# Moving the next exponential and the level pass in the last stage of a token tower

**Profile.** The page is one execution under the profiler, slowest core; times in us unless marked ns, Lnnn a source line. Parts: engine busy times, 40 slices in busy tenths (PEclk is TensorE's granted clock), DMA queues, the critical chain, the costliest instruction groups (busy, mean ns, idle before and its releaser), DMA issues.

```text
span 13702.8 us, 137773 instructions
## 1 busy us (share of the span) xinstructions
PE 9409.6 (69%) x37421; PEld 4950.2 (36%) x38012; DVE 9239.2 (67%) x23139; ACT 6625.3 (48%) x13997; POOL 7008.5 (51%) x5868
## 2 busy tenths in 40 slices
PE   1557455545554656368888888888888888888887
PEld 0334122212223213224444444444444444444444
DVE  3331888888884884677666676767666676767661
ACT  0111333333331002156666666666666666666664
POOL 3000466656660000067666676666666666666662
PEclk9655677777775777589999999999999999999996
DMA  1000222222220000012121222122121212121210
GB/s 25 1 15 2 79 105 105 106 90 105 105 99 4 13 12 8 16 51 61 51 59 50 59 55 55 53 55 55 52 55 52 60 50 59 52 54 52 58 53 21
DMA packets 538566, 723.03 MB, mean 53 GB/s; under 512 B 412866, under 2 KB 420593, under 8 KB 503386
## 3 DMA queue, kind: packets, MB, share of 16 engines
q1 hardware_dynamic: 369418, 376.55, 8.9%
q0 software_dynamic: 168448, 338.54, 8.7%
HBM read 697.87 MB, written 8.42 MB: 52 GB/s over the span
## 4 chain that ended last, share of the span: by engine, by line
PE 28%; ACT 14%; DVE 7%; issue 5%; DVEq 2%; POOL 1%; another core or an unknown queue 0%; ACTq 0%; DMA 0%; POOLq 0%
PE l3m_O L2356 6%; ACT l3m_spread L2482 5%; PE l3m_S L2339 5%; PE l3m_DX L2378 4%; ACT l3m_V L2524 3%; PE l3m_acc L2388 3%; PE l3m_T L2346 3%; ACT l3m_prob L2511 2%; PE l3m_S L2378 2%; PE l3m_DX L2379 1%; PE l3m_T L2306 1%; ACT l3m_W L2528 1%; POOL l3m_got L2281 1%; DVEq L2664 1%; PE l3m_T L2324 1%
## 5 line engine op out<-in xcount | busy, mean ns | idle before, releaser
L2281 POOL DMA_INDIRECT l3m_got<-in_l_table,l3m_row x5120 | 5057.4, 988 | 2597.8 <-issue 1529.1
L2482 ACT ACTIVATE l3m_spread<-l3m_got,l3m_weight 128x128 f32<-128x128 f32 x5120 | 1927.7, 494 | 45.9 <-issue 35.8
L2388 PE MATMUL l3m_acc<-l3m_W,l3m_values 128*128 128x512 f32 x3072 | 1690.1, 632 | 215.7 <-ACT l3m_W L2528 192.9
L1262 POOL TENSOR_TENSOR m_mul<-m_st,m_wide_c 128x2048 f32<-128x2048 f32 x256 | 1157.2, 4520 | 149.9 <-DVE m_st L1415 143.7
L2757 DVE SCALAR_TENSOR_TENSOR tower_h<-l3m_O,l3m_pinv,tower_h 128x64 f32<-128x64 f32 x512 | 145.2, 284 | 1409.3 <-PE l3m_O L2356 1392.1
L1295 PE MATMUL m_W<-m_mul,tower_ident 128*128 128x512 f32 (+1 forms) x1536 | 837.8, 667 | 206.5 <-POOL m_mul L1262 205.7
L2520 ACT ACTIVATE l3m_probT<-l3m_T 128x512 f32<-128x512 f32 (+3 forms) x1280 | 679.9, 531 | 567.9 <-PE l3m_T L2346 560.6
L2528 ACT ACTIVATE l3m_W<-l3m_DX 128x512 f32<-128x512 f32 x971 | 579.8, 597 | 646.3 <-PE l3m_DX L2379 637.2
L1308 PE MATMUL m_W<-m_split,l1a_sel 128*128 128x512 bf16 x968 | 356.2, 452 | 777.8 <-DVE m_st L1415 758.5
L2356 PEld LDWEIGHTS l3m_O<-l3m_vo_g,l3m_probT 128*128 128x128 f32 x5440 | 743.6, 201 | 242.6 <-ACT l3m_probT L2520 171.3
L2356 PE MATMUL l3m_O<-l3m_vo_g,l3m_probT 128*128 128x64 f32 x5440 | 764.3, 282 | 59.9 <-ACT l3m_probT L2520 58.9
(11 more groups left out here) (695 smaller groups left out, 19781.2 us busy)
## 6 DMA issues: line engine op xcount, KB each, us to landing
m_wide_c<-l1a_c SPq DMA_DIRECT2D x256, 1024.0 KB, 4.6
l3m_got<-in_l_table,l3m_row POOLq DMA_INDIRECT x5120
l3m_values<-in_l_table SPq DMA_DIRECT2D x288, 256.0 KB
l0i_img<-in_l_x SPq DMA_DIRECT2D x4, 1024.0 KB, 8.1
l2r_x<-l2a_hT SPq DMA_DIRECT2D x8, 512.0 KB, 5.5
qp_inw<-in_q_inw SPq DMA_DIRECT2D x1, 2336.0 KB, 7.8
l_kept<-l0t_xt,l0t_row POOLq DMA_INDIRECT x128, 2.2
l1a_c<-m_mul SPq DMA_DIRECT2D x16, 128.0 KB, 2.6
```

The costliest lines, as they stand in the source:

```text
L1262: pool.tensor_tensor(mul[:, k % 2], st[:, k % 2], wide_c[:, k % CRING], ALU.mult).then_inc(multiplied, 1)
L2281: pool.indirect_dma_start(got[:, unit % GOT, j, :], None, table, bass.IndirectOffsetOnAxis(ap=row[:, unit // QUAD % RING, unit % QUAD, j:j ...
L2388: pe.matmul(acc[:], values[:, tile, :], W[:], start=(tile == 0), stop=(tile == TILES - 1)).then_inc(blended, 1)
L2482: copy = act.activation(spread[:, unit % 2, :, j], got[:, unit % GOT, j, :], ACT.Copy, scale=weight[:, g % RING, t, j:j + 1])
```

**Timings so far.**

| | before |
|---|---|
| median of the runs | 13709.36 us |
| the profiled execution's own time | 13704.53 us |
| its span | 13702.8 us |
| TensorE matmul busy, whole span | 9409.6 us (69%) |
| VectorE busy | 9239.2 us (67%) |
| ScalarE busy | 6625.3 us (48%) |
| GpSimd busy | 7008.5 us (51%) |

**Computes.**

```python
# x: (4, 2048, 64), 8 heads, 4096 keys and values of a head
kv_scores, indices = _pk(x, Wq_pk, pk_keys)     # two top 16 of 64, top 16 of their pairs, softmax
k = einsum('bnhk,bnhkd->bnhd', kv_scores, keys_table[ind])
v = einsum('bnhk,bnhkd->bnhd', kv_scores, values_table[ind])
sim = where(causal, einsum('bihd,bjhd->bhij', q, k), neg)
out = einsum('bhij,bjhd->bhid', softmax(sim), v)
return out @ Wo
```

**Modification.** ScalarE's `attend` of the next tile moves from the start of that tile's sub-step into the last turn of the sub-step in front, behind the last `grow` (the exponential `W`) and ahead of the extra copy, the weighing of gathered rows and the next lift. On TensorE the level pass of a piece now always stands in front of the blend of the preceding piece; before, it did so only where the two pieces use different banks.

```diff
             def onward(k):
-                if other(k):
-                    level(k)
+                level(k)
                 if k >= 1:
                     blend(k - 1)
-                if not other(k):
-                    level(k)
...
             for s in range(STEPS):
                 n, todo = tile_at(s), pieces(s)
                 mine, share = copies(s), -(-COPIES // 4)
-                if n is not None:
-                    attend(n)
+                coming = tile_at(s + 1)
                 if todo:
                     lift(todo[0])
                 part_up(mine[0:share])
+                if coming is not None and turns(s) == 0:
+                    attend(coming)
                 for c in range(turns(s)):
                     if c < chunks(s):
                         take_flip(n, c)
                     if c < len(todo):
                         grow(todo[c])
+                    if coming is not None and c == turns(s) - 1:
+                        attend(coming)
                     for use in extras(s)[c:c + 1]:
                         take_extra(use, (s + 2 - QUAD * LAG) // QUAD % 2)
                     part_up(mine[(c + 1) * share:(c + 2) * share])
```

**Effect.** Run time went down by 1.6%.

| | before | after |
|---|---|---|
| median | 13709.36 us | 13498.92 us (13486.88 to 13502.46, 4 runs) |
| beside it on the same chips | 13716.21 us | ratio 0.984, 95% interval 0.9825 to 0.9856 |
| profiled execution, own span | 13702.8 us | 13500.7 us |
| TensorE's mean granted clock | 0.845 | 0.846 |
| last stage (from 5700 us): scores wait for the exponential | 474.2 us, 388 times | 252.4 us, 205 times |

The kernel is 217 us faster (13716.21 - 13498.92), 1.6%, inside the forecast range and 89 us short of its middle. The stretch up to 5800 us holds the same work in both (VectorE busy for 3905 us before and 3903 us after), and the first instruction of the last stage starts at 5808.7 us before and at 5813.2 us after, so the whole difference comes from the last stage.

A forecast was written before the change was run, and what follows sets the result against it. The prediction took TensorE, busiest but unsaturated, to lose its time in hand-overs with ScalarE in the last stage. Terms: 350 - 100 + 50 = 300 us gained, forecast 13410 us, range 13240 to 13600.

The forecast's parts named there:

- Which wait bounds the stage: Last stage, TensorE: busiest but not saturated, loses hand-overs with ScalarE; largest for its matmuls, scores waiting for the exponential, 439.7 us.
- How much of that wait goes: Scores' wait for the exponential on TensorE: 350 us of 439.7 us gained by starting the exponential right behind the last W.
- 100 us as given back to the late maximum: ScalarE's wait for the row maximum, 129.1 us, grows by about 100 us where VectorE decodes or ranks.
- The reason given: VectorE waits 1255.2 us for the mixing products, so most row maxima are early and don't forbid the exponential's earlier start.
- The extra copy behind the exponential: ScalarE's extra copy comes 1.5 us later, mostly under the scores (1.98 us).
- The level pass, 50 us: TensorE's level pass ahead of the blend: lift starts about 1 us earlier, shortening the 363.8 us wait for V; 50 us counted.
- The way to the slower side: ScalarE stands before VectorE's late maximum, other work behind it, losing more than 439.7 us: 13800 us; chance of slower 0.11.

**Why the prediction was right, and where it was too large.**

**The main cause.** The scores of the next tile no longer wait for the exponential as often: it starts right behind the sub-step's last W and runs while TensorE does the level pass and the blend. TensorE's wait there fell from 474.2 to 252.4 us in the whole last stage, and the kernel from 13716 to 13499 us, ratio 0.984 (0.9825 to 0.9856). With the exponential's move alone, and the level pass left as it was, it took 13519 us, so the move is 197 of the 217 us.

**Which wait bounds the stage: right.** TensorE was said to lose its time in hand-overs with ScalarE, the wait for the exponential first. The wait fell by 222 us, the time by 217 us. That the two are so near is partly chance, since other waits moved too.

**How much of that wait goes: over-sized.** I took 350 us of the 439.7 us that the scores waited between 6500 and 13600 us as gained, and 100 us as given back to the late maximum, 250 us net; in a stretch as long the wait fell by 197 us, and the move alone brought 197 us of time. The 350 us is the term that was too large. In the whole last stage, 157.3 of the 474.2 us stood behind a late maximum before the change already, where an earlier place in ScalarE's list gives nothing, and after it this part is 226.4 us; the other part fell from 316.9 to 26.0 us. The reason given, that VectorE waits 1255 us for the mixing products and most maxima are therefore early, is true of most (in the kernel before, 76 of 512 exponentials waited for theirs), but an engine's idle time doesn't keep its next result from being late. Where VectorE decodes (77 times) it waited 398 us for mixing products before the change, and decoded only then, so that the idle time and the late maximum stand in the same sub-step. All late maxima stand behind ranking or decoding, and the worst behind the wait for a quad's last blend as well, in one place 10 us long. ScalarE's wait for the maximum rose by 113 us (141.1 to 253.6), close to the 100 us foreseen; what was missed is that a late maximum keeps TensorE's wait too. With VectorE's maximum moved ahead of the wait for the last blend, the sum of the gathered rows and the second half of decode or rank, the scores' wait fell to 39.6 us and the time to 13355 us: this shows that what was left of the wait was the late maximum and not ScalarE's order. The exponential ahead of W, with the maximum left late, gave 13628 us.

**The extra copy behind the exponential costs little: right.** Its delay of 1.5 us was said to lie mostly under the scores. With the exponential placed behind that copy instead of ahead of it the kernel took 13511 us, the same within the interval.

**The level pass, 50 us: right in size alone, too large beside the other part.** The level pass in front of the blend was to let the lift start sooner. Alone it brought 65 us (13652 us). Beside the exponential's move it brought 20 us, and in a kernel in which the maximum too comes early and the exponential stands ahead of W 11 us; neither of these two can be told from nothing. In one long sub-step, with the level pass alone, it shortens the time from one piece's cross to the next from 3.84 to 3.25 us. I added the two terms as if they were apart, but together they give 45 us less than the sum of the two alone. Why they overlap was only argued, from ScalarE's one list in which lift, copies and exponential stand; no run settles it.

**The way to the slower side,** ScalarE standing before a late maximum with all else behind it, is real: it waited 253.6 us there. But it never outweighed the gain: even with the exponential one place further ahead, where that wait is 367.2 us, the kernel took 13628 us against 13716. The Trainium skill says in "PSUM — Partial Sum Buffer", section "Engine vs sequencer instructions", that the queues of ScalarE and VectorE are strictly first in, first out. The trace agrees: no copy or lift that was ready overtook the exponential in its idle 4.91 us. The level pass of the next piece had ended at 9233.91 us, and its lift, behind the exponential in the list, started at 9240.75.

**The open end.** A version that beats both kernels came out of it: the changed kernel with the next tile's maximum moved forward on VectorE as above, 13349 and 13355 us in two runs, and with the exponential ahead of W too, 13325 and 13328 us. What limits it now isn't settled. The largest wait of TensorE's matmuls in it is that of the cross for the lift, 470 us in the first of the two and 463 us in the second, where it was 369.5 us in the changed kernel. The rise lies where ScalarE can't weigh further gathered rows before VectorE, with the maximum now in front, has summed the last ones: TensorE's waits right behind such places rose from 34.0 to 136.6 us. Whether another order of VectorE's list gets this back was not run.

**What to carry to other kernels.**

When one engine waits for another's late instruction, moving that instruction forward gains only up to the moment at which its own input is ready, so follow the chain one link further (here to VectorE's maximum) before giving the whole wait to the gain. The sum of an engine's idle time doesn't show that its results are early: look at the sub-steps in which it has most to do, and count how much of the wait already stands behind a late input. In lists that each engine runs in order, place what another engine waits for ahead of work that nobody waits for yet, on every engine of the chain; here the second move, on VectorE, was worth another 144 us.

**What the runs showed of the hardware.**

A long wait of TensorE can cost more than its length. In a wait of 5.03 us in which its matmuls stood idle, for an exponential whose row maximum was late, the granted clock fell. These are the windows of the changed kernel around that wait: stretch, its length, busy time of each engine with its instructions, then the granted clock as the third number from the end.

```profile
9232.00:9235.50 3.50, 2.61 (x8) 0.70 (x7) 2.96 (x6) 1.20 (x3) 2.59 (x4) 1.00 0.17 48
9235.50:9240.50 5.00, 0.07 (x1) 0.00 (x0) 4.53 (x13) 1.26 (x3) 3.78 (x5) 0.65 0.19 52
9240.50:9243.50 3.00, 2.90 (x7) 1.22 (x7) 2.56 (x18) 1.89 (x6) 2.39 (x3) 0.50 0.26 68
9243.50:9247.00 3.50, 3.50 (x14) 2.53 (x14) 3.27 (x8) 1.28 (x3) 2.59 (x3) 0.50 0.16 40
9247.00:9250.00 3.00, 3.00 (x18) 1.88 (x17) 2.83 (x3) 2.16 (x5) 2.69 (x2) 0.97 0.17 44
```

The clock went from full speed (2.4 GHz) to 0.50 (1.2 GHz) within the idle stretch, at 9236.96 us, and came back at 9247.20. The scores behind the wait, in six matmul records, took 2.92 us. In the kernel with the maximum moved forward on VectorE, the scores of the same tile, with no idle time of the matmuls ahead of them, took 1.55 us, and the granted clock was 1.00 in this stretch:

```profile
9176.00:9180.50 4.50, 3.14 (x10) 1.00 (x9) 2.62 (x6) 3.37 (x7) 3.49 (x4) 1.00 0.20 58
9180.50:9184.00 3.50, 3.43 (x16) 1.71 (x17) 3.08 (x9) 2.85 (x9) 2.68 (x3) 1.00 0.22 61
```

Over the whole program this is small: the mean granted clock is 0.846 in the changed kernel's profiled execution and 0.849 with the early maximum, and the changed kernel's own runs lie between 0.846 and 0.851.
